# A transformer block with self and cross attention: new order of all steps, and rows loaded ahead of the first weights

**Profile.** How to read it: one execution, slowest core, us unless ns; L and a number is a source line. 1 busy time by engine, 2 the same in 40 slices (tenths; PEclk the granted TensorE clock), 3 DMA queues, 4 the chain that set the end, 5 groups by cost and what they waited for, 6 DMA issues and landing times.

```text
span 244.9 us, 4621 instructions; the slowest of 8 cores (241.6 to 244.9 us)
## 1 busy us (share of the span) xinstructions
PE 224.2 (92%) x1724; PEld 173.5 (71%) x1724; DVE 153.6 (63%) x264; ACT 103.6 (42%) x202; POOL 114.7 (47%) x93
## 2 busy tenths in 40 slices
PE   7439999999999999999997996999999689989995
PEld 7438788677678767777683765786877456759995
DVE  3686772643784357694878786058548975877343
ACT  3135547236237306244160442807574613715521
POOL 1262237859545916939397692605057902422000
PEclk9958999999999999999999797999999958999999
DMA  4970000040012010161505012019410100100001
GB/s 137 312 259 1 3 0 0 3 86 4 0 6 83 23 24 0 45 151 22 131 0 174 0 16 53 0 37 316 123 25 1 22 3 22 24 0 0 0 4 43
DMA packets 11845, 13.17 MB, mean 54 GB/s; under 512 B 5520, under 2 KB 9328, under 8 KB 11376
## 3 DMA queue, kind: packets, MB, share of 16 engines
q1 hardware_dynamic: 11680, 12.87, 19.7%
q10 hardware_dynamic: 144, 0.01, 0.0%
HBM read 12.58 MB, written 0.26 MB: 52 GB/s over the span
## 4 chain that ended last, share of the span: by engine, by line
PE 62%; POOL 13%; issue 8%; DVE 7%; DMA 4%; ACT 4%; SPq 1%; DVEq 0%; POOLq 0%
PE psum L500 38%; POOL prob_sums L1232 11%; PE psum L616 6%; PE psum L633 6%; DMA wv<-in_sa_wv 4%; PE psum L592 3%; PE psum L601 3%; ACT probs L1101 2%; PE psum L748 2%; DVE prob_sums L943 2%; PE psum L731 2%; PE psum L783 2%; DVE recip L948 1%; DVE h_both L883 1%; POOL wv_lo L1211 1%
## 5 line engine op out<-in xcount | busy, mean ns | idle before, releaser
L1101 ACT ACTIVATE probs<-psum 128x512 f32<-128x512 f32 (+1 forms) x80 | 41.2, 612 | 41.0 <-PE psum L601 40.9
L1232 POOL TENSOR_TENSOR prob_sums<-prob_sums,probs 128x512 f32<-128x512 f32 x39 | 50.4, 1293 | 6.1 <-ACT probs L1101 0.7
L923 DVE TENSOR_REDUCE max_parts<-psum 128x1 f32<-128x512 f32 x64 | 40.2, 683 | 18.6 <-PE psum L592 18.6
L948 DVE RECIPROCAL recip<-psum 128x256 f32<-128x256 f32 x16 | 28.0, 1753 | 17.0 <-PE psum L500 17.0
L500 PE MATMUL psum<-h_both,pair_wqk_hi 128*128 128x512 f32 (+1 forms) x96 | 28.8, 387 | 7.0 <-DVE h_both L883 7.0
L1204 POOL TENSOR_TENSOR pair_wqk_lo<-pair_wqk,pair_wqk_hi 128x512 fp32r<-128x512 f32 (+1 forms) x12 | 14.8, 1239 | 39.6 <-DVE pair_wqk_hi L889 20.8
L616 PEld LDWEIGHTS psum<-queries,keys 64*128 64x128 f32 x384 | 29.1, 201 | 4.2 <-issue 1.1
L616 PE MATMUL psum<-queries,keys 64*128 64x256 f32 x384 | 31.0, 297 | 0.1
L633 PE MATMUL psum<-probs,values 128*64 128x256 f32 x256 | 30.2, 383 | 0.0
L1232 POOL TENSOR_TENSOR prob_sums<-probs 128x512 f32<-128x512 f32 (+1 forms) x12 | 15.4, 1285 | 30.4 <-ACT probs L1101 30.4
L500 PEld LDWEIGHTS psum<-h_both,pair_wqk_hi 128*128 128x128 f32 x96 | 17.5, 200 | 12.6 <-issue 8.3
(11 more groups left out here) (118 smaller groups left out, 420.0 us busy)
## 6 DMA issues: line engine op xcount, KB each, us to landing
pair_wqk<-in_qk_self SPq DMA_DIRECT2D x8, 256.0 KB, 5.7
w<-in_ff_w SPq DMA_DIRECT2D x1, 2048.0 KB, 11.5
probs<-in_x SPq DMA_DIRECT2D x4, 256.0 KB, 5.6
wv<-in_sa_wv SPq DMA_DIRECT2D x2, 512.0 KB, 9.0
pair_wo<-in_sa_wo SPq DMA_DIRECT2D x8, 128.0 KB, 7.0
pair_wqk<-in_q_cross SPq DMA_DIRECT2D x8, 128.0 KB, 2.4
pair_wo<-in_ca_wo SPq DMA_DIRECT2D x8, 128.0 KB, 2.4
w<-in_ff_w SPq DMA_DIRECT2D x1, 1024.0 KB, 5.5
```

The costliest lines, as they stand in the source:

```text
L923: dve.tensor_reduce(m_part[:, J % 2, h, t, half:half + 1], psum[:, bank_of(item, h), :], AX.X, ALU.max).then_inc(s_x_read, 1)
L948: dve.reciprocal(recip[:, G % 2, :], psum[:, sums_bank(G), OWN:2 * OWN]).then_inc(s_recip, 1)
L1101: act.activation(probs[0:n, U % NPROBS, h].rearrange("p t q -> p (t q)"), psum[0:n, bank_of(item, h), :], ACT.Exp, scale=SCALE).then_inc(s ...
L1232: pool.tensor_tensor(total, first, prob(J, i)[0:n], ALU.add).then_inc(s_acc, 1)
```

**Old kernel.**

| | us |
|---|---|
| time, median of 3 runs (lowest to highest) | 248.87 (248.71 to 250.42) |
| the profiled execution's own time | 246.7 |
| its span, slowest core (all cores: 241.6 to 244.9) | 244.9 |
| TensorE busy with products (share) | 224.2 (92%) |
| VectorE busy | 153.6 (63%) |
| GpSimd busy | 114.7 (47%) |
| ScalarE busy | 103.6 (42%) |
| mean granted TensorE clock, cores 0 to 7 | 0.957 to 0.972 |

**Reference program.**

```python
def _attention(xq, xkv, wq, wk, wv, wo, bo):
    q = (xq @ wq).reshape(B, S, N_HEADS, D_HEAD)
    k = (xkv @ wk).reshape(B, T, N_HEADS, D_HEAD)
    v = (xkv @ wv).reshape(B, T, N_HEADS, D_HEAD)
    attn = jax.nn.softmax(jnp.einsum('bihd,bjhd->bhij', q, k) * D_HEAD ** (-0.5), axis=-1)
    return jnp.einsum('bhij,bjhd->bihd', attn, v).reshape(B, S, D_ATTN) @ wo + bo

h = _layernorm(x, ln1_g, ln1_b)
x = _attention(h, h, sa_wq, sa_wk, sa_wv, sa_wo, sa_bo) + x
h = _layernorm(x, ln2_g, ln2_b)
x = _attention(h, cond_emb, ca_wq, ca_wk, ca_wv, ca_wo, ca_bo) + x
h = _layernorm(x, ln3_g, ln3_b)
p = h @ ff_w1 + ff_b1
a, gate = (p[..., :D_FF], p[..., D_FF:])
h = a * jax.nn.gelu(gate, approximate=False) @ ff_w2 + ff_b2
return h + x
```

**Patch.** The whole list of steps is laid anew: the same steps in another order, on all engines at once. On the load queue, the first pair's query and key weights are issued behind all four loads of rows instead of between the second and the third. The diff, cut to the beginning, the cross stage and the end of the list:

```diff
-    do(("root", 0), ("stats", 0))
+    do(("stats", 0))
     do(("ring", FIRST_RING))
-    do(("split", "qk", 0), ("split", "wv", 0), ("centre", 0), ("warm", 13, PV_BANK), ("stats", 1), ("warm", 6, PV_BANK), ("turn", 0, 0))
-    do(("turn", 0, 1), ("root", 1), ("h_low", 0), ("h_low", 1), ("centre", 1), ("Q_low", 0), ("K", 0, 0), ("Q", 0), ("turn", 1, 0), ("turn", 1, 1))
-    do(("fill",), ("V", 0, 0), ("move", 0), ("split", "qk", 1), ("h_low", 2), ("V", 0, 1), ("K", 0, 1), ("V", 0, 2), ("h_low", 3), ("K_low", 0, 0))
-    do(("move", 1), ("bias", 0), ("load", "qk", 4), ("K_low", 0, 1), ("table", "Exp"), ("X", 0, 0), ("X", 0, 2), ("split", "ctx"), ("X", 0, 1))
-    do(("split", "o", 0))
+    do(("centre", 0), ("load", "qk", 4), ("warm", 13, PV_BANK), ("root", 0), ("split", "qk", 0), ("turn", 0, 0), ("turn", 0, 1), ("split", "wv", 0))
+    do(("warm", 6, PV_BANK), ("h_low", 0), ("root", 1), ("move", 0), ("K", 0, 0), ("h_low", 1), ("Q", 0), ("stats", 1), ("centre", 1), ("V", 0, 0))
+    do(("K_low", 0, 0), ("turn", 1, 0), ("turn", 1, 1), ("h_low", 2), ("V", 0, 1), ("h_low", 3), ("V", 0, 2), ("V", 0, 3), ("V", 0, 4), ("Q_low", 0))
+    do(("load", "qk", 5), ("split", "qk", 1), ("split", "qk", 2), ("K", 0, 1), ("V", 0, 5), ("bias", 0), ("K_low", 0, 1), ("X", 0, 0), ("X", 0, 2))
+    do(("table", "Exp"), ("fill",), ("X", 0, 1), ("X", 0, 3), ("columns", 0), ("K", 1, 0), ("K_low", 1, 0), ("K", 1, 1), ("move", 1), ("K_low", 1, 1))
+    do(("Q", 1), ("V", 0, 6), ("V", 0, 7), ("split", "wv", 1), ("Q_low", 1), ("X", 1, 0), ("X", 1, 1), ("split", "qk", 3), ("S", 0, 0), ("S", 0, 1))
+    do(("S", 0, 2))
     do(("ring", RING))
-    do(("X", 0, 3), ("columns", 0), ("load", "qk", 5), ("K_low", 1, 0), ("K_low", 1, 1), ("K", 1, 0), ("K", 1, 1), ("V", 0, 3), ("Q_low", 1))
-    do(("Q", 1), ("V", 0, 4), ("move", 2), ("split", "qk", 2), ("V", 0, 5), ("X", 1, 0), ("split", "wv", 1), ("S", 0, 0), ("K_low", 2, 0))
-    do(("S", 0, 1), ("S", 0, 2), ("S", 0, 3), ("X", 1, 1), ("K", 2, 0), ("V", 0, 6), ("V", 0, 7), ("V", 1, 0), ("X", 1, 2), ("load", "qk", 6))
+    do(("P", 0, 0), ("P", 0, 1), ("P", 0, 2), ("P", 0, 3), ("P", 0, 4), ("P", 0, 5), ("X", 1, 2), ("X", 1, 3), ("columns", 1), ("Q_low", 2))
+    do(("S", 0, 3), ("load", "qk", 6), ("split", "qk", 4), ("K_low", 2, 0), ("load", "qk", 7), ("K_low", 2, 1), ("K", 2, 0), ("V", 1, 0), ("K", 2, 1))
...
-    do(("move", 11), ("Q_low", 13), ("recip", 8), ("D", 8), ("normalise", 8), ("bias", 1), ("split", "qk", 14), ("cross_P", 0, 0), ("cross_P", 0, 1))
-    do(("move", 12), ("cross_X", 4), ("move", 13), ("cross_S", 2), ("Q", 14), ("D", 9), ("recip", 9), ("cross_P", 1, 0), ("cross_P", 1, 1), ("Y", 8))
+    do(("Q_low", 13), ("split", "ff", 2), ("load", "qk", 15), ("Q", 13), ("D", 8), ("cross_P", 0, 0), ("split", "qk", 14), ("cross_P", 0, 1))
+    do(("split", "qk", 15), ("cross_S", 2), ("cross_X", 4), ("D", 9), ("cross_P", 1, 0), ("cross_P", 1, 1), ("split", "o", 9), ("Q", 14))
...
@@
             for n in range(4):
                 sp.dma_start(x_all[:, 2 * n:2 * n + 2, :], io["x"][n]).then_inc(s_x[n], 16)
-                if n == 1:
-                    load("qk", 0)
+            load("qk", 0)
             load("wv", 0)
             load("qk", 1)
             load("qk", 2)
```

More of the change, by code:

```diff
@@ L89, in schedule @@
[L89 to L116, removed]
@@ L117, in schedule @@
-    do(("move", 10), ("cross_X", 1), ("Q", 11), ("table", "Exp"), ("cross_V", 1, 1), ("Q_low", 11), ("cross_X", 2), ("cross_S", 0))
-    do(("load", "qk", 15), ("cross_S", 1), ("Q_low", 12), ("cross_X", 3), ("Q", 12), ("Q", 13))
-    do(("ring", CROSS_RING))
-    do(("move", 11), ("Q_low", 13), ("recip", 8), ("D", 8), ("normalise", 8), ("bias", 1), ("split", "qk", 14), ("cross_P", 0, 0), ("cross_P", 0, 1))
-    do(("move", 12), ("cross_X", 4), ("move", 13), ("cross_S", 2), ("Q", 14), ("D", 9), ("recip", 9), ("cross_P", 1, 0), ("cross_P", 1, 1), ("Y", 8))
@@ L122, in schedule @@
[L122 to L129, removed]
@@ L130, in schedule @@
-    do(("cross_P", 6, 1), ("D", 15), ("bias", 2), ("o_high", 13), ("cross_P", 7, 0), ("table", "Sqrt"), ("cross_P", 7, 1), ("root", 3), ("Y", 13))
-    do(("Y", 14), ("Y", 15), ("warm", 12, PV_BANK), ("table", "Gelu"), ("centre", 3), ("turn_own", 1), ("warm", 5, PV_BANK), ("gate", 0))
-    do(("hidden_high", 0), ("h_low", 5), ("linear", 0), ("linear", 1), ("linear", 2))
-    do(("ring", RING))
-    do(("gate", 1), ("gate", 2), ("hidden_low", 0), ("gate", 3), ("gate", 4), ("gate", 5), ("hidden_high", 1), ("hidden_low", 1), ("linear", 3))
@@ L135, in schedule @@
-    do(("hidden_low", 2), ("hidden_low", 3), ("linear", 4), ("hidden_low", 4), ("hidden_high", 2), ("linear", 5), ("hidden_high", 3))
-    do(("hidden_high", 4), ("linear", 6), ("down", 0), ("linear", 7), ("gate", 6), ("down", 1), ("store",), ("hidden_low", 5), ("hidden_low", 6))
-    do(("gate", 7), ("hidden_high", 5), ("hidden_low", 7), ("down", 2), ("down", 3), ("hidden_high", 6), ("hidden_high", 7), ("down", 4), ("down", 5))
-    do(("down", 6), ("down", 7), ("residual", 2))
+    do(("centre", 0), ("load", "qk", 4), ("warm", 13, PV_BANK), ("root", 0), ("split", "qk", 0), ("turn", 0, 0), ("turn", 0, 1), ("split", "wv", 0))
@@ new lines, in schedule @@
+    do(("Q", 1), ("V", 0, 6), ("V", 0, 7), ("split", "wv", 1), ("Q_low", 1), ("X", 1, 0), ("X", 1, 1), ("split", "qk", 3), ("S", 0, 0), ("S", 0, 1))
+    do(("S", 0, 2))
+    do(("ring", RING))
+    do(("P", 0, 0), ("P", 0, 1), ("P", 0, 2), ("P", 0, 3), ("P", 0, 4), ("P", 0, 5), ("X", 1, 2), ("X", 1, 3), ("columns", 1), ("Q_low", 2))
+    do(("S", 0, 3), ("load", "qk", 6), ("split", "qk", 4), ("K_low", 2, 0), ("load", "qk", 7), ("K_low", 2, 1), ("K", 2, 0), ("V", 1, 0), ("K", 2, 1))
+    do(("Q", 2), ("recip", 0), ("V", 1, 1), ("P", 0, 6), ("move", 2), ("P", 0, 7), ("D", 0), ("S", 1, 0), ("S", 1, 1), ("S", 1, 2), ("S", 1, 3))
@@ new lines, in schedule @@
+    do(("split", "ctx"), ("X", 2, 0), ("K", 3, 0), ("V", 1, 2), ("V", 1, 3), ("P", 1, 0), ("split", "qk", 5), ("o_high", 0), ("P", 1, 1))
+    do(("normalise", 0), ("K_low", 3, 0), ("X", 2, 1), ("X", 2, 2), ("load", "qk", 8), ("recip", 1), ("o_low", 0), ("Q_low", 3), ("K_low", 3, 1))
+    do(("X", 2, 3), ("columns", 2), ("load", "o", 5), ("P", 1, 2), ("normalise", 1), ("P", 1, 3), ("P", 1, 4), ("P", 1, 5), ("P", 1, 6), ("P", 1, 7))
+    do(("D", 1), ("K", 3, 1), ("Q", 3), ("move", 3), ("move", 4), ("split", "o", 0), ("V", 1, 4), ("V", 1, 5), ("split", "o", 1), ("X", 3, 0))
@@ new lines, in schedule @@
+    do(("X", 3, 1), ("V", 1, 6), ("o_high", 1), ("Y", 0), ("X", 3, 2), ("S", 2, 0), ("o_low", 1), ("S", 2, 1), ("S", 2, 2), ("split", "qk", 6))
+    do(("S", 2, 3), ("X", 3, 3), ("Q", 4), ("K", 4, 0), ("load", "ca_wv"), ("K", 4, 1), ("V", 1, 7), ("columns", 3), ("K_low", 4, 0), ("Q_low", 4))
+    do(("K_low", 4, 1), ("Y", 1), ("X", 4, 0), ("X", 4, 1), ("X", 4, 2), ("load", "o", 6), ("recip", 2), ("normalise", 2), ("P", 2, 0))
+    do(("K_low", 5, 0), ("P", 2, 1), ("Q_low", 5), ("P", 2, 2), ("P", 2, 3), ("P", 2, 4), ("P", 2, 5), ("P", 2, 6), ("P", 2, 7), ("K_low", 5, 1))
@@ new lines, in schedule @@
+    do(("load", "o", 7), ("D", 2), ("S", 3, 0), ("S", 3, 1), ("S", 3, 2), ("S", 3, 3), ("K", 5, 0), ("move", 5), ("K", 5, 1), ("Q", 5), ("Y", 2))
+    do(("X", 4, 3), ("columns", 4), ("X", 5, 0), ("P", 3, 0), ("P", 3, 1), ("load", "o", 8), ("split", "qk", 7), ("P", 3, 2), ("P", 3, 3))
+    do(("P", 3, 4), ("P", 3, 5), ("P", 3, 6), ("P", 3, 7), ("recip", 3), ("D", 3), ("normalise", 3), ("S", 4, 0), ("S", 4, 1), ("S", 4, 2))
+    do(("S", 4, 3), ("X", 5, 1), ("P", 4, 0), ("P", 4, 1), ("P", 4, 2), ("X", 5, 2), ("X", 5, 3), ("columns", 5), ("K_low", 6, 0), ("Q_low", 6))
@@ new lines, in schedule @@
+    do(("K_low", 6, 1), ("split", "ca_wv", 0), ("Q", 6), ("K", 6, 0), ("K", 6, 1), ("Y", 3), ("S", 5, 0), ("split", "ca_wv", 1), ("X", 6, 0))
+    do(("X", 6, 1), ("load", "ca_wk"), ("P", 4, 3), ("P", 4, 4), ("P", 4, 5), ("P", 4, 6), ("P", 4, 7), ("D", 4), ("X", 6, 2), ("S", 5, 1))
+    do(("S", 5, 2), ("S", 5, 3), ("recip", 4), ("X", 6, 3), ("Q", 7), ("Q_low", 7), ("normalise", 4), ("K", 7, 0), ("K", 7, 1), ("Y", 4))
+    do(("load", "qk", 9), ("K_low", 7, 0), ("columns", 6), ("K_low", 7, 1), ("X", 7, 0), ("X", 7, 1), ("P", 5, 0), ("add", 5, 6), ("add", 5, 7))
@@ new lines, in schedule @@
+    do(("P", 5, 1), ("P", 5, 2), ("S", 6, 0), ("S", 6, 1), ("X", 7, 2), ("P", 5, 3), ("P", 5, 4), ("P", 5, 5), ("P", 5, 6), ("move", 6), ("recip", 5))
+    do(("P", 5, 7), ("D", 5), ("normalise", 5), ("X", 7, 3), ("columns", 7), ("S", 6, 2), ("S", 6, 3), ("add", 6, 5), ("Y", 5), ("load", "w2"))
+    do(("P", 6, 0), ("P", 6, 1), ("P", 6, 2), ("P", 6, 3), ("add", 6, 6), ("P", 6, 4), ("add", 6, 7), ("P", 6, 5), ("load", "qk", 10), ("P", 6, 6))
+    do(("P", 6, 7), ("D", 6), ("S", 7, 0), ("S", 7, 1), ("load", "o", 9), ("load", "o", 10), ("recip", 6), ("S", 7, 2), ("S", 7, 3), ("P", 7, 0))
@@ new lines, in schedule @@
```

(28 more changed lines are left out.)

**Outcome.** New time over old: 0.904, so faster.

The new kernel takes 226.43 us (median of 4 runs, 226.12 to 227.48) against 249.64 us for the one before: a ratio of 0.904, 95% interval 0.893 to 0.916. That is 23 us less, where 3 were forecast. Some executions are disturbed (the cores of one die, or of both, stay at the lower clock for much longer); the times and ratios of the experiments, and of the kernel before beside them, are of undisturbed ones, and two experiments have only one such.

A forecast was written before the change was run, and what follows sets the result against it. The prediction took TensorE, busy for 92% of the span, as the bound, with only its idle time to be won. A start 3.0 us earlier, passed on, gave 248.87 - 3.0 = 245.9 us, range 242.3 to 249.6.

The forecast's parts named there:

- TensorE bounds the kernel, and its idle time is all that can be won: Whole kernel: TensorE is busy for 92% of the span, operations and their sizes stay, so only its idle time can shrink.
- The start comes 2.5 to 3.7 us earlier: Beginning: first real products, at 16.00 us before, come at 13.5 us, or 3.7 us earlier if subtractions take half; 3 taken.
- a side note: Beginning: the 2.43 us of subtractions might take half as long without the value weights' subtraction beside them on GpSimd.
- The load behind the rows lets the weights land near 9.9 us: Beginning: the first pair's weights, landed at 9.20 us before, should land near 9.9, when the last rows arrive there.
- The shift should be passed on: After the start: TensorE is saturated up to 108 us, so the earlier start of about 3 us should be passed on.
- From 108 to 150 us TensorE idles 4.3 us because GpSimd is busy: From 108 to 150 us: TensorE idles 4.3 us while GpSimd is busy 30.6 of 42; the shift was let through.
- The reordering of the later pairs and of the cross stage adds and takes about 1 us each: Later pairs and cross stage: their new order was expected to add and take about 1 us each.
- The strongest way to the other side: Long GpSimd stretch absorbs the gain, TensorE idles twice its 4.3 us, clock falls: 252 us; slower by over 1%: 0.15.

**Why the prediction missed.**

The main cause of the outcome: in the old order VectorE's subtractions and additions with both operands in SBUF stood beside runs of GpSimd subtractions (0.54 us became 4.22, 0.69 became 2.83), TensorE ran out of work behind them, idled, and then ran at half clock; the new order keeps the two apart where it matters.

For the cross stage this is shown. It took 53.3 to 56.6 us on the eight cores of the old kernel and 47.8 to 49.3 on those of the new one. In the old order with nothing changed but four waits, which hold GpSimd back until VectorE is done, it took 47.1 to 48.8, and the kernel 238.2 us instead of 248.0 (ratio 0.957). With new work until the sum of pair 4 and old order behind it, the kernel took 242.3 us; with GpSimd made to wait at three places and nothing else changed, 228.3, which is 1.8 above the new kernel.

By the medians of the eight cores, the span went from 243.3 to 224.1 us. Of these 19.2 us, 3.0 are the start, 9.1 the rest of self attention, and 7.1 the cross stage. The 9.1 are shown only in part. The new order until the sum of pair 4 gave 7.6 us together with the start, the waits on GpSimd then 3.5, the finer order of what follows 1.0. The trace says where that time was: on the profiled core TensorE idled 4.7 us between the first products and the second norm and 0.01 after the change; 4.2 of them were two waits, 1.83 and 2.41 us, each behind a VectorE addition of 2.8 us beside GpSimd, and each followed by 3.4 us at half clock.

Point by point:

- *TensorE bounds the kernel, and its idle time is all that can be won.* Half right. On the slowest core idle time fell by 11.8 us, but busy time fell by 7.4 us with the same products. The prediction read busy as work and priced no clock, though the page before had four stretches with a low clock and one window stood at 0.95. Products that nobody reads, put into the old order's gaps, brought 248.0 us to 243.3 (ratio 0.978) with VectorE's long instructions still there. The Trainium skill, page "TensorE: Matmul & The Clock Gate", section "HAM oscillation — how this bites in real kernels", has idle waits between bursts of products throttle the clock so that the next burst starts cold; the trace agrees, with a granted clock of 0.64 and 0.51 from 196 to 204 us, after a gap of 3.42 us that ended at 196.97.
- *The start comes 2.5 to 3.7 us earlier.* Right: 3.6 us on the slowest core, 3.0 on the middle one. The weights were split at 9.73 us (forecast 9.9), the copy took 0.53, and the subtractions 1.35 us of chain (2.43 before), since the value weights' subtraction no longer ran beside the first of them. The mechanism of the meetings was in this step, as a side note (the subtractions might take half as long without GpSimd beside them); it was not looked for elsewhere.
- *The load behind the rows lets the weights land near 9.9 us.* Right, and of no weight: with the load put back the new kernel takes 226.9 us.
- *The shift should be passed on.* Wrong for the start alone: with only the beginning changed, 3.1 us at the first products of the middle core were 2.2 us at the second norm and gone at the third, as the cross stage then took 57.5 us on the middle core (55.0 before). That is one execution. In the new kernel the start's gain came through, with the gaps behind it closed.
- *From 108 to 150 us TensorE idles 4.3 us because GpSimd is busy.* Wrong in the cause, as far as is shown. GpSimd's own work is only a little less after (27.3 of 42 us instead of 30.6), with TensorE idle for 0.01. Part of what held TensorE was VectorE, whose addition of 0.69 us took 2.83 at 130.71 us beside a weight subtraction. How much that one meeting cost is not shown by itself: making GpSimd wait there moved its own additions back, and the second norm came only 2.3 us earlier (middle core).
- *The reordering of the later pairs and of the cross stage adds and takes about 1 us each.* This is the step that failed. The prediction put it at nothing in sum and gave no reason. The cross stage gave 6.2 us on the slowest core (55.2 to 49.0; 48.8 in the old order with GpSimd waiting) and 7.1 on the middle one. Self attention from the first products to the second norm gave 9.4 and 9.1 us. A row of 1466 ns as the mean of an instruction whose like takes 0.42 us was in the trace and would have pointed there.
- *The strongest way to the other side: GpSimd's additions absorb the gain and a longer idle gap drags the clock down.* The clock was the right thing to fear, with the sign reversed: the old order had that already.

The Trainium skill, page "GPSIMD Engine Reference", section "1. Specifications", says that GpSimd shares its SBUF interfaces with VectorE and contends with VectorE instructions that have two SBUF inputs. The trace agrees: VectorE's subtraction took 4.22 us beside three GpSimd subtractions and 0.54 us when they waited.

What stays open: how the 9.1 us of self attention divide between meetings, the context weights' earlier place and the order of the pairs. In the old order, waits on GpSimd alone gave 2.3 of them, and an attempt to mend it by moving nine steps ended at 240.6 us, with new waits in self attention although the long additions were gone from it.

**What to carry to other kernels.**

Look in the trace for a kind of instruction whose single pieces differ in length; if the long ones have two SBUF operands and run beside GpSimd, let GpSimd wait for them at the places where TensorE's next products depend on them, as four waits alone took this kernel from 248.0 to 238.2 us. Price an idle gap of TensorE with the windows behind it, by granted clock, as busy time at half clock is lost time too. The one meeting put in where TensorE had other work cost little (0.8 us of the middle core's cross stage), so mend the uncovered ones first.

**What the runs showed of the hardware.**

- A VectorE subtraction with two SBUF operands that had started just ahead of a run of back-to-back GpSimd subtractions finished only after the whole run: 4.20 to 4.22 us on all 8 cores of the old kernel, against 0.52 to 0.55 with GpSimd held back. In the new kernel with two extra subtractions it got through after the first of them, in 2.48 us, and the second then took 2.55 to 2.57 us instead of 2.36.
- GpSimd pays too, where VectorE is first. In the old kernel a subtraction of 96x1024 took 2.35 us at 130.63, when a VectorE addition began 0.08 us after it and took 2.83 us. The same subtraction took 2.75 us at 134.21, when a VectorE addition had begun 0.15 us ahead of it and took 0.68 us.
- A fall of the granted clock to 0.5 can outlast its gap by far: after 3.41 us of idle time one core stayed at half clock for about 20 us with TensorE busy 4.00 of every 4.00 us, while other cores of the same execution had spent 3 to 7 us at half clock in all (worked out from their clocks in windows of 8 us, 0.59 to 0.98 each). Behind the same gap in the kernel before, the slowest core spent about 7 us at half clock and another about 10. Why the length differs is not shown.
